# A six-layer network on one core: the routed feed-forward's weight pairs multiplied once on the chip

### What does this kernel compute?

```
queries = x[top 128 tokens by x @ w_qr[g]]          # 128 x 128
key_values = x[top 64 tokens by x @ w_kvr[g]]       # 64 x 128
q = queries @ w_q[g].T ; k, v = split(key_values @ w_kv[g].T)   # 8 heads of 64
v = v * sigmoid(score of the key token)
k, v = concat(null_k, k), concat(null_v, v)         # 65 keys
attn = softmax(q @ k.T * 64 ** -0.5)
o = (attn @ v, heads side by side) @ w_out[g].T     # 128 x 128
o = o * sigmoid(score of the query token)
result = mean of the o of all groups that picked the token, else null_token
```

### Which lines change?

A score is q k^T = x_q (W_q^T W_k) x_k^T for one head, and an output is attn (x_k W_v^T W_o^T). The change multiplies both pairs of a head on the chip, once, in the head of `ffn(0)`, and uses the products `wqk` and `wvo` (4 groups, 8 heads, 128x128 each) in both routed feed-forwards.

- `fold(n)`, n = 0 to 7: 8 matmuls with 64 rows of contraction and 128 columns on PE, two heads in the two halves of the rows; `folded(n)`: one evacuation of 128x1024 by ACT, placed behind each chunk of normalised rows and behind the centred weights. Two PSUM buffers are used in turn. 16 small matmuls make the null keys' products (`nullqk`), and the 16 of L1580 are moved behind the count handshake and made only in `ffn(0)`.
- The four raw weights, now loaded with head rows on the partitions and keys first, lie in the space of S; DVE waits for all folds before it writes S.
- Projection: no query projection. `tproj`: 8 matmuls of 128 columns (`wqk` times XK), evacuated by ACT (128x1024) to `T_`; `vproj`: 2 matmuls of 512 columns (XK times `wvo`), evacuated by ACT in four pieces of 64x512. DVE evacuates nothing. `scores(n)` is 2 matmuls of 260 columns with XQ as the stationary side.
- Softmax: `pv` and `evac_o` are gone; `outp(n - 1)` multiplies the transposed probabilities directly by V, in two PSUM banks used in turn. DVE's order is `softmax(n)`, `norm(n - 1)`, `evac_out(n - 3)`. Pm has three slots.
- kT's clearing, V's clearing, and the second load of the null values are gone. POOL copies the null keys twice (128x32) instead of four times.

```diff
+        raws = v["S"][:, 0:4 * G * FE].rearrange("p (w g e d) -> p w g e d", w=4, g=G, e=ET)
+        wk_n, wq_n, wv_n, wo_n = (raws[:, w] for w in range(4))
+        nvT = v["S"][:, 4 * G * FE:4 * G * FE + G * ET * FH].rearrange("p (g x) -> p g x", g=G)
...
         sp.dma_start(wr[:, :], a["wr"]).then_inc(sem("const_in"), 16)
-for n in ("wq", "wk", "wv", "wout", "nullk", "nulltok"):
-    dst = {"wq": wq[:, :], "wk": wk[:, :], "wv": wv[:, :], "wout": wout[:, :, :, :],
-           "nullk": nullk[:, :, :], "nulltok": nulltok[:, :]}[n]
-    sp.dma_start(dst, a[n]).then_inc(sem("ffnw_in"), 16)
+sp.dma_start(wk_n, a["wk"]).then_inc(sem("wqk_in"), 16)
+sp.dma_start(wq_n, a["wq"]).then_inc(sem("wqk_in"), 16)
+sp.dma_start(wv_n, a["wv"]).then_inc(sem("wvo_in"), 16)
+sp.dma_start(wo_n, a["wout"]).then_inc(sem("wvo_in"), 16)
+sp.dma_start(nullk[:, :, :], a["nullk"]).then_inc(sem("null_in"), 16)
+sp.dma_start(nvT[:, :, :], a["nvT"]).then_inc(sem("null_in"), 16)
+sp.dma_start(nulltok[:, :], a["nulltok"]).then_inc(sem("null_in"), 16)
...
         attn(i)
-    if kind == "ffn":
-        if i:
-            sp.wait_ge(*x_of(i, NC - 1))
-        sp.dma_start(nvT[:, :, :], a["nvT"]).then_inc(sem("nullv_in", i), 16)
...
                                 ).then_inc(sem("xn_parts", i), 1)
-    pool.wait_ge(sem("ffnw_in"), 16 * 6)
-    pool.wait_ge(*at("scaled", i, 2))
-    nc.gpsimd.memset(kT[:, :, :, :, :, :], 0.0).then_inc(sem("kzero", i), 1)
-    pool.wait_ge(*at("kzero", i, 1))
+    pool.wait_ge(sem("folded"), 2 * G + 1)
     for b in range(B):
-        for r in range(2):
-            ins = nc.gpsimd.tensor_copy(kT[:, :, :, b, r, NK:KEYS],
-                                        nullk[:, r, :].rearrange("p (g e o) -> p g e o", g=G, o=1))
-        ins.then_inc(sem("nullk", i), 1)
+        nc.gpsimd.tensor_copy(T_[:, :, b, :, NK:KEYS],
+                              nullqk[:, :].rearrange("p (g h o) -> p g h o", g=G, o=1)).then_inc(sem("nullk", i), 1)
     pool.wait_ge(*at("posTs", i, 1))
...
                           ).then_inc(sem("posTs", i), 1)
     dve.wait_ge(*at("posTs", i, 1))
+    if i == 0:
+        dve.wait_ge(sem("folds"), 2 * G)
+        dve.wait_ge(sem("nullp"), 2)
     for t in range(NT):
...
         mx = sm[:, 32 + 8 * (n % 2):40 + 8 * (n % 2)]
         link(nc.vector.tensor_reduce(mx, s, AX.X, ALU.max))
-        if n >= 2:
-            dve.wait_ge(*at("prob", i, n - 1))
+        if n >= 3:
+            dve.wait_ge(*at("prob", i, n - 2))
         for k in range(2):
-            ins = nc.vector.tensor_tensor(Pm[:, n % 2, 4 * k:4 * k + 4, :],
+            ins = nc.vector.tensor_tensor(Pm[:, n % 3, 4 * k:4 * k + 4, :],
                                           ps[:, 2 * (n % 2) + k, 0:4 * KEYS].rearrange("p (h j) -> p h j", h=4),
                                           mx[:, 4 * k:4 * k + 4].unsqueeze(2).broadcast_to([P, 4, KEYS]),
                                           ALU.subtract)
...
         if g == 0:
             sigmoids(0)
-        dve.wait_ge(*at("kproj", i, g + 1))
-        for r in range(2):
-            rows = slice(64 * r, 64 * r + 64)
-            ins = nc.vector.tensor_copy(kT[rows, g, :, :, r, 0:NK],
-                                        ps[rows, 2, :].rearrange("p (e b k) -> p e b k", e=ET, b=B))
-        ins.then_inc(sem("kT", i), 1)
...
-    def evac_o(n):
-        dve.wait_ge(*at("oTp", i, n + 1))
-        if n >= 2:
-            dve.wait_ge(*at("outp", i, n - 1))
-        nc.vector.tensor_copy(oT[:, n % 2], ps[:, 6, :].rearrange("p (e q) -> p e q", e=ET)
-                              ).then_inc(sem("oT", i), 1)
     def evac_out(n):
         g, b = n // 2, n % 2
         dve.wait_ge(*at("outp", i, n + 1))
-        nc.vector.tensor_scalar(O[:, b, g, 0:D], ps[:, 7, D * (n % 2):D * (n % 2) + D],
+        nc.vector.tensor_scalar(O[:, b, g, 0:D], ps[:, 6 + n % 2, 0:D],
                                 qs[:, 32 + n:33 + n], None, ALU.mult).then_inc(sem("O", i), 1)
-    for n in range(NB + 4):
-        if 0 < n < NB:
+    for n in range(1, NB + 3):
+        if n < NB:
             softmax(n)
-        if 0 <= n - 3 < NB:
-            evac_o(n - 3)
-        if n < NB:
-            norm(n)
-        if 0 <= n - 4 < NB:
-            evac_out(n - 4)
+        if n <= NB:
+            norm(n - 1)
+        if n >= 3:
+            evac_out(n - 3)
...
     nc.scalar.activation(GT[64:96], ps[64:96, 4, 0:SEG], ACT.Copy)
     nc.scalar.activation(GT[96:128], ps[96:128, 5, 0:SEG], ACT.Copy).then_inc(sem("L", i), 1)
     act.wait_ge(*at("offset", i, 1))
+
+    def folded(n):
+
+        act.wait_ge(sem("folds"), n + 1)
+        bank = 2 * (n % 2)
+        nc.scalar.activation((wqk, wvo)[n // G][:, n % G].rearrange("p (e r) d -> p r e d", r=2),
+                             ps[:, bank:bank + 2, :].rearrange("p r (e d) -> p r e d", e=ET), ACT.Copy
+                             ).then_inc(sem("folded"), 1)
+
     for c in range(NC):
         for t in range(4 * c, 4 * c + 4):
             ins = normal_row(t)
         act.wait_ge(*at("xn_high", i, 2 * c + 1))
         nc.scalar.activation(XnP[0][:, 4 * c:4 * c + 4], Xn[:, 4 * c:4 * c + 4], ACT.Copy
                              ).then_inc(sem("xn_high", i), 1)
+        if i == 0:
+            folded(c)
     if i == 0:
         centred_weights()
+        for n in range(NC, 2 * G):
+            folded(n)
+        act.wait_ge(sem("nullp"), 1)
+        nc.scalar.activation(nullqk[:, :], ps[:, 7, 64:64 + G * FH], ACT.Copy).then_inc(sem("folded"), 1)
+        act.wait_ge(sem("nullp"), 2)
+        nc.scalar.activation(nullvo[0:FH].rearrange("p g d -> p (g d)"), ps[0:FH, 0, :], ACT.Copy
+                             ).then_inc(sem("folded"), 1)
     preload(ACT.Exp)
...
                              ).then_inc(sem("expsig", i), 1)
     for g in range(G):
-        act.wait_ge(*at("qproj", i, g + 1))
-        nc.scalar.activation(qT[:, g].rearrange("p e b q -> p (e b q)").rearrange("p (k n) -> p k n", k=2),
-                             ps[:, 0:2, :], ACT.Copy).then_inc(sem("qT", i), 1)
+        act.wait_ge(*at("tproj", i, g + 1))
...
             for r in range(2):
                 ins = nc.scalar.activation(
-                    V[64 * r:64 * r + 64, g, b, :, FDH * r:FDH * (r + 1)],
-                    ps[of_b, 3 + g % 2, :].rearrange("p (e r d) -> p e r d", e=ET, r=2)[:, :, r, :], ACT.Copy,
+                    V[64 * r:64 * r + 64, g, b, :, :],
+                    ps[of_b, 2:4, :].rearrange("p c (e r d) -> p (c e) r d", e=2, r=2)[:, :, r, :], ACT.Copy,
                     scale=qs[of_b, 40 + g:41 + g])
...
     def evac_PT(n):
         act.wait_ge(*at("PTp", i, n + 1))
         if n >= 2:
-            act.wait_ge(*at("oTp", i, n - 1))
+            act.wait_ge(*at("outp", i, n - 1))
         nc.scalar.activation(PT[:, n % 2].rearrange("p e q -> p (e q)"), ps[:, 4, :], ACT.Copy)
-        nc.scalar.activation(PTn[0:FH, n % 3, :], ps[0:FH, 5, 0:NQ], ACT.Copy).then_inc(sem("PT", i), 1)
...
                      start=True, stop=True)
     ins.then_inc(sem("logits", i), 1)
+
+    def fold(n):
+
+        if n == 0:
+            pe.wait_ge(sem("wqk_in"), 32)
+        if n == G:
+            pe.wait_ge(sem("wvo_in"), 32)
+        if n >= 2:
+            pe.wait_ge(sem("folded"), n - 1)
+        of_row, to = ((wk_n, wq_n), (wv_n, wo_n))[n // G]
+        for e in range(ET):
+            for r in range(2):
+                rows = slice(64 * r, 64 * r + 64)
+                ins = mm(ps[:, 2 * (n % 2) + r, D * e:D * (e + 1)], of_row[rows, n % G, e, :], to[rows, n % G, e, :],
+                         start=True, stop=True)
+        ins.then_inc(sem("folds"), 1)
+
     if i == 0:
+        for n in range(G):
+            fold(n)
         pe.wait_ge(sem("smallw_in"), 48)
         pe.wait_ge(*at("L", i, 1))
         pe.wait_ge(*at("scaled", i, 2))
         mm(ps[:, 6, 0:3 * D], centre, attw[:, AW_KQV:AW_KQV + 3 * D], start=True, stop=True
            ).then_inc(sem("centre"), 1)
+        fold(G)
+        fold(G + 1)
         pe.wait_ge(sem("centred"), 2)
         mm(ps[:, 7, 0:E_], centre, moec[:, MC_WG:MC_WG + E_], start=True, stop=True).then_inc(sem("centre"), 1)
-    pe.wait_ge(sem("ffnw_in"), 16 * 6)
-    pe.wait_ge(*at("nullv_in", i, 16))
-    for g in range(G):
-        for e in range(ET):
-            ins = mm(ps[0:FH, 0, D * g:D * (g + 1)], nvT[:, g, FH * e:FH * (e + 1)], wout[:, g, e, :],
-                     start=(e == 0), stop=(e == ET - 1))
-    ins.then_inc(sem("sigp", i), 1)
+        for n in range(G + 2, 2 * G):
+            fold(n)
+        pe.wait_ge(sem("null_in"), 48)
+        pe.wait_ge(sem("centred"), 4)
+        for n in range(G * ET):
+            ins = mm(ps[:, 7, 64 + 2 * n:66 + 2 * n], wq_n[:, n // ET, n % ET, :], nullk[:, :, n], start=True, stop=True)
+        ins.then_inc(sem("nullp"), 1)
     pe.wait_ge(*at("pos", i, 1))
     mm(ps[:, 5, SEG:SEG + 2], whole, sm[:, 4:6], start=True, stop=True)
```

(73 more changed lines are left out.)

72 lines of the change are left out of this document (34 added, 38 removed).

### What did one profiled run look like?

The page is one execution under the profiler, slowest core; times in us unless marked ns, Lnnn a source line. Parts: engine busy times, 40 slices in busy tenths (PEclk is TensorE's granted clock), DMA queues, the critical chain, the costliest instruction groups (busy, mean ns, idle before and its releaser), DMA issues.

```text
span 884.5 us, 13419 instructions
## 1 busy us (share of the span) xinstructions
PE 671.1 (76%) x4694; PEld 499.8 (57%) x4694; DVE 485.9 (55%) x1449; ACT 438.0 (50%) x835; POOL 332.6 (38%) x393
## 2 busy tenths in 40 slices
PE   4389798379999993287996498988649657988980
PEld 2266785122222242266896487878537646877880
DVE  7878748931111129877748144445457843454563
ACT  6374324579999978264316333334324642333440
POOL 1390322213223323371303545655340073655443
PEclk8589999769999998599998599999859878999996
DMA  9100000567000000000002745556220056655554
GB/s 340 47 0 1 1 1 1 185 237 248 2 1 1 1 1 4 0 1 1 1 1 54 243 147 175 171 181 195 83 76 1 2 149 214 200 157 159 185 151 151
DMA packets 35687, 83.36 MB, mean 94 GB/s; under 512 B 5024, under 2 KB 19872, under 8 KB 35104
## 3 DMA queue, kind: packets, MB, share of 16 engines
q1 hardware_dynamic: 30496, 71.87, 25.0%
q0 software_dynamic: 5120, 10.58, 4.0%
HBM read 65.62 MB, written 16.81 MB: 93 GB/s over the span
## 4 chain that ended last, share of the span: by engine, by line
PE 55%; DVE 21%; ACT 10%; issue 8%; DMA 3%; POOL 1%; another core or an unknown queue 0%; SPq 0%; DVEq 0%; ACTq 0%
PE ps L1921 17%; PE ps L1932 7%; PE ps L1833 6%; PE ps L1602 3%; PE ps L1728 3%; ACT arena L1414 3%; PE ps L1816 3%; DVE arena L708 2%; PE ps L1700 2%; DVE arena L706 2%; PE ps L1709 1%; ACT Xn L1239 1%; DVE stats L613 1%; DVE arena L785 1%; DMA arena<-xs,wq 1%
## 5 line engine op out<-in xcount | busy, mean ns | idle before, releaser
L1921 PE MATMUL ps<-arena 128*128 128x256 f32 (+1 forms) x768 | 163.7, 367 | 34.3 <-issue 31.1
L1921 PEld LDWEIGHTS ps<-arena 128*128 128x128 f32 x768 | 134.5, 204 | 54.2 <-issue 34.6
L1469 ACT ACTIVATE arena<-ps,arena 128x256 f32<-128x256 f32 (+1 forms) x192 | 83.6, 439 | 164.2 <-issue 71.0
L958 DVE SCALAR_TENSOR_TENSOR arena<-ps,arena 128x256 f32<-128x256 f32 (+1 forms) x192 | 83.5, 438 | 124.3 <-ACT arena L1469 101.3
L1414 ACT ACTIVATE arena<-ps 128x1024 f32<-128x1024 f32 (+2 forms) x160 | 135.7, 955 | 3.4 <-PE ps L1816 2.2
L586 POOL DMA_INDIRECT yd<-arena,wq x80 | 78.8, 985 | 110.6 <-DVE arena L980 96.5
L550 POOL DMA_INDIRECT arena<-xs,wq x80 | 77.8, 972 | 31.2 <-issue 21.0
L1833 PE MATMUL ps<-arena 128*32 128x512 f32 (+3 forms) x768 | 82.7, 502 | 2.7 <-DVE arena L1191 1.6
L538 POOL TENSOR_SCALAR_AFFINE_SELECT arena<-arena 128x512 f32<-128x512 f32 x64 | 40.8, 637 | 111.0 <-ACT arena L1414 111.0
L1932 PE MATMUL ps<-arena 128*128 128x128 f32 x640 | 79.5, 275 | 2.0 <-DVE arena L980 2.0
L1932 PEld LDWEIGHTS ps<-arena 128*128 128x128 f32 x640 | 75.2, 192 | 2.5 <-issue 2.4
(11 more groups left out here) (295 smaller groups left out, 1272.0 us busy)
## 6 DMA issues: line engine op xcount, KB each, us to landing
arena<-in_wall SPq DMA_DIRECT2D x48, 836.0 KB
arena<-scr_q SPq DMA_DIRECT2D x8, 512.0 KB, 6.6
arena<-scr_k SPq DMA_DIRECT2D x8, 512.0 KB, 8.3
arena<-yd SPq DMA_DIRECT2D x8, 512.0 KB, 5.4
xs<-Xn SPq DMA_DIRECT2D x8, 260.0 KB, 5.0
scr_q<-arena SPq DMA_DIRECT2D x4, 384.0 KB, 4.1
scr_k<-arena SPq DMA_DIRECT2D x4, 384.0 KB, 3.9
arena<-xs,wq POOLq DMA_INDIRECT x80
```

The costliest lines, as they stand in the source:

```text
L958: nc.vector.scalar_tensor_tensor(out=hT[:, j % 2, f, 0:rows], in0=ps[:, 3 + k % 3, 0:rows], scalar=raw[:, slot, EW_BB + f:EW_BB + f + 1], ...
L1469: nc.scalar.activation(sl[:, k % 3, 0:rows], ps[:, k % 3, 0:rows], ACT.Silu, bias=raw[:, slot, EW_BA + f:EW_BA + f + 1]).then_inc(sem("sil ...
L1921: ins = mm(ps[:, bank, 0:rows], raw[:, slot, w + P * f:w + P * (f + 1)], xTt[:, j % 2, 0:rows], start=True, stop=True)
```

### How long did it take before?

| | |
|---|---|
| median of three runs | 840.73 us |
| span of the profiled execution | 884.5 us |
| busy share of the span: PE, DVE, ACT, POOL | 76%, 55%, 50%, 38% |
| share of the chain that ended last: PE, DVE, ACT, issue, DMA, POOL | 55%, 21%, 10%, 8%, 3%, 1% |
| `ffn(0)`: head, gather, projection, softmax, scatter | 45.3, 16.9, 25.0, 38.5, 16.3 us |
| `ffn(2)`: head, gather, projection, softmax, scatter | 40.8, 16.9, 23.4, 38.3, 15.7 us |

### What was expected?

PE was taken to bound the softmax turns, with DVE, ACT and POOL chains at their ends. Terms 2.9 + 1.3 + 7.4 + 7.2 - 1.5 = 17.3, taken as 17, gave 823.7 us; own range 819 to 828, wider 814 to 832.

### What happened to the run time?

Change in run time: -1.3%.

The changed kernel takes 833.0 us (median of 4 runs, 831.72 to 833.28), the kernel before beside it 841.55 us (4 runs, 840.03 to 842.59). The comparison of the runs gives a ratio of 0.987, 95% interval 0.985 to 0.989. The quotient of the two medians of the first comparison is 0.990, just above its interval, so the size is known no better than the two ratios say: a gain of some 8 to 11 us, well outside what could be taken for no change. The 17 us forecast were too many by a third to a half.

What follows compares the result with a forecast made beforehand.

Steps and rivals of the forecast that it cites:

- the projection: Projection stages of both routed feed-forwards: DVE's copies vanish and the chain is freed, gaining 2.9 and 1.3 us.
- the softmax stages: Softmax stages of both sub-layers: PE loses `pv`, a turn falls from 3.82 to 3.35 us, gaining 7.4 and 7.2 us.
- the head: Head of `ffn(0)`: added folds and null products delay position transposes and gather, costing 1.5 us (0 to 5).
- my walk: Projection of `ffn(0)`, followed step by step from the first v evacuation: first maximum at 84.3, stage 22.1 us.
- A turn of PE: Softmax loop: PE's remaining work of one turn, transposes, output product and scores, takes 2.93 us.
- the formula: Softmax loop: two turns take PE's 2.93 plus 3.76 us from scores' end to transposes, 6.69 together, so one takes 3.35.
- the list: Softmax stage: start times of each unit's transposes from the first maximum; scatter starts at 31.1 us, 29.3 at full clock.
- X3: Softmax stage: start of the fourth transposes, counted from the first maximum, at 16.1 us.
- X7: Softmax stage: start of the last transposes, counted from the first maximum, at 27.45 us.
- The sign that I had named: Head of `ffn(0)`: a PE clock of 0.5 between 20 and 38 us would make the forecast wrong upwards.
- rival B: Smaller gain, 828 to 834 us: v pieces 0.96, turn near 3.8 or head 5 us, one or two of these; chance 0.18.
- C (843): Slower rival: folds in the head all at half clock, each waiting for ACT, 20 us late, 843 us; chance 0.02.

Runs made afterwards that it cites:

- null_between: Changed kernel with the null values' matmuls moved between the folds, half before fold 5 and half behind it: 830.6 us, ratio 0.986 to the kernel before.
- two_slots: Changed kernel with two probability slots instead of three and each unit's sum directly behind its subtraction: 836.8 us, ratio 0.992 to the kernel before.
- kept_busy: Changed kernel with unused identity matmuls, ten ahead of the first transposes and six ahead of the seventh: 832.8 us, ratio 0.986 to the kernel before.

### Why was the prediction right or wrong?

**Direction and mechanism: right.** PE's share of a turn gave way to a loop over DVE, POOL and PE, as the waits in the timeline show. The stretch between the two routed feed-forwards kept its length (231.4 to 232.3 us from the first scatter's end to the second gather in two profiles of each kernel). The stretch behind them is 390.6 us in the kernel before (repeat) and 391.3 and 395.1 in the changed kernel; profiles of the same work there differ by as much.

**Size: 17 forecast, 8.5 by the medians, 11 by the ratio, 8 by the repeat's ratio.** The kernel's time of 833.0 lies 1 us above the range of 814 to 832; the ratio 0.987, applied to the 840.7 before, gives 829.8, within it; the repeat's 0.990 gives 832.5, just outside. So the time is at the range's edge, and outside the forecast's own 819 to 828. By the first profiles' stages the sum of 17.3 became 12.5: 2.2 + 0.6 in the projection, 4.3 + 6.5 in the softmax stages, 1.1 lost in the head; the repeat of the changed kernel against the same profile gives 2.2 + 0.6 + 6.2 + 6.3 - 2.3 = 13.0. With both profiles of each kernel averaged, and the mean head of six, it is 1.9 for the projections (4.2 forecast), 12.5 for the softmax stages (14.6 forecast) and 3.0 for the head (1.5 forecast): 11.4 instead of 17.3. All three terms were sized too well, none of them alone makes the difference. The steps:

- *Projection, 4.2 forecast, 2.8 measured, 1.9 on average.* Value pieces take 2.77 / 4 = 0.69 us (forecast 0.65), `T` 1.03. `vproj(3)` ends some 0.8 us later than in my walk, since each one takes about 2.0 us and not 1.78. The stage is 22.8 instead of 22.1 us. And against the repeat of before, whose clock did not fall in the projection (23.3 us), only 0.6 + 0.6 remain. The 2.9 us forecast for `ffn(0)` had taken a fall of the clock in one execution for a part of the stage; in the repeat of before the fall is in the softmax stage instead.
- *A turn of PE, the term that was mis-sized for the loop: 3.15 instead of 2.93.* The other part held (3.71 for 3.76), and so did the formula. Four to five turns at 0.08 make 0.4 us.
- *First units.* The second maximum came 2.4 us behind the first in `ffn(0)` and 2.1 in `ffn(2)`, not 1.5, because the second scores wait for the last value piece (V(3) out at 86.9, maximum at 88.57). The walk had let V(3) out in time. The first transposes come 0.6 to 0.9 us late by it (5.76 and 6.12 for 5.2); with the pieces split they came at 5.06. But nothing of this reaches the end: the fourth transposes come at 15.7 to 16.1 us in the changed kernel's four stages, where the list had X3 = 16.1, since the two turns behind the first transposes took 6.3 to 6.8 us instead of the 7.1 that I had allowed with a low clock. That this part came out is two errors against each other.
- *Last units.* From the fourth transposes to the last (X3 to X7) it is 12.1 to 12.3 us in three of the four stages, where the list had 11.35, and from the last ones to the scatter 4.0 for 3.65. These 1.1 to 1.3 us are what the list was short of by itself.
- *Clock in the softmax stage.* I had allowed for the fall at the start. In `ffn(0)` of the first profile it fell a second time at the end, and the output product beside the seventh unit's transposes took nearly twice its time (1.91 instead of 1.06 us; the transposes 1.11 for 0.66):

```profile
112.00:114.00 2.00, 1.26 (x6) 1.18 (x7) 0.42 (x2) 0.00 (x0) 2.00 (x4) 0.66 0.00 0
114.00:116.00 2.00, 2.00 (x10) 1.77 (x9) 0.00 (x0) 0.74 (x2) 2.00 (x3) 0.50 0.00 0
```

PE had waited 1.7 us for POOL before it. In the repeat the clock held there and the stage took 32.3 instead of 34.2.
- *The head, 1.5 forecast, 3.0 on average.* "It fits the gap at full clock exactly, and costs 2.3 if cold" was about the null values alone. That the folds' last pair and the null keys, which stand ahead of the counts' sums, double as well was in my range for the last fold (32.4 to 36), but I left the null keys at 3.8 us and at full clock; they take 4.0 there (null_between) and 7.0 at half (two_slots). The head costs 0.4 to 5.8 us from profile to profile. The sign that I had named, a clock of 0.5 between 20 and 38 us, is there in part of each of the six. The median falls in the range of rival B, but none of B's three conditions came in full (pieces 0.69 us for 0.96, turn 3.43 for 3.8, head 3.0 for 5): it is a little of each. C (843) did not come: in the execution with the longest low clock, kept_busy, it was 0.50 from 22 to 44 us, and even there the gather started at 51.0 and not 20 us late.
- *The folds themselves* were cheaper than in my sum's middle: 1.09 us at full clock for 8 matmuls of 64 rows and 1.9 at half, not 1.78 and 3.56. The rule that the forecast cited from the Trainium skill (TensorEngine Tiling (Array Packing), Key Properties), that tiles of different rows work in parallel, agrees with the trace: 1.09 is near the 0.9 which I had worked out by it. The conclusion that the head's price would then be near 0 did not follow, because the null products are the larger piece.
- *Sums.* Two sums of the list are a little off: X4 = 12.3 + 2.93 + 3.76 is 18.99 and not 18.95, and the scatter's start comes to 31.0 and not 31.1. Spreading the 43.8 us by which the profiled span is longer over the whole kernel was wrong too; they lie behind the second scatter's start.

What stays open: what makes the granted clock fall in the head in one execution and not in the next, even while PE is busy; and up to 3 us between the sum of the stages (11.4) and the times (8 to 11), which is less than the layers behind differ between profiles of the same work (from the second scatter to the end 389.7 to 395.1 us).

### What carries over to other kernels?

When weights are folded on the chip, the saving lies in the steady loop and the price in the head, where no loop averages it: list each new instruction of the head at both clocks and look which handshake it stands ahead of, a row of 16 tiny matmuls included. When a product is taken out of a PE-bound turn, look for the loop that takes over. In this one, where two units are under way, a turn is the average of PE's remaining turn and the chain over the other engines, and both must be worked out with the remaining products as they will be shaped, not as they were. A single profile's stage with a clock under 1.00 is no base for a gain: take a second profile first.

### What did the runs show of the hardware?

- The granted clock stayed at 0.50 (1.2 of 2.4 GHz) while PE was busy without a gap: 4.00 of 4.00 us in 32 to 36 and in 36 to 40 in the run with two slots, and 14.00 of 14.00 us from 30 to 44 in kept_busy. The work there was the last folds, matmuls of 2 columns and the null values. In the run with null values between the folds, folds and null keys went at full clock from 30.8 to 36. The clock also fell while PE was busy: in the repeat of the changed kernel it was 0.93 from 32 to 36 and 0.50 from 36 to 42, with 4.00 of 4.00 and 6.00 of 6.00 us busy. The same instructions in PE's order had different clocks in different executions.
- Sixteen matmuls with 128x128 weights and 2 columns (32 records) take 3.99 us at full clock and 6.99 at half: as long as some 2,300 columns at the earlier trace rows's 0.89 us for 512. One of them, with 2 columns, takes 0.25 us where one with 128 columns takes 0.22. That it is the loading of the weights that is paid is likely and not shown.
- Eight float32 matmuls of 64 rows and 128 columns, alternating between the two row halves, take 1.09 us at full clock, where 1,024 columns with all rows would take 1.78 by the earlier trace rows.
